# Attention and rail feed-forward layer on 8 cores: the first layer norm in a new order, rails combined beside pair 1, denominator sums one slot later

## The edit

Loads: x quarter 0 goes first on the SyncE queue, the constants behind it, quarter 2 waits for the first pair's query and key weights; the weight loads of pairs 0 and 1 wait for quarters 1 and 3 of x. The rail matrices are loaded after the norm, into other places. The rails are combined in eight units R at the head of pair 1's filling, emptied by VectorE, in place of the 32 groups at the start that ScalarE emptied.

Norm: ScalarE casts chunks 0 to 3 of each quarter (`casta`), VectorE chunks 4 to 7. VectorE takes the next quarter's variance before the last two `apply` steps. TensorE makes K, Q and both V units of a quarter behind the sums of the next one. ScalarE empties the first 14 of these units, with squares taken from PSUM.

Sequence 1 makes all K, then all Q, then all V, with SQ and BP inside V units. In both sequences the matmuls on `DS` move from three slots behind their first score to four.

```diff
@@ cols_of, Plan @@
-        for sp in range(4):
-            self.pre += [("K", 0, sp), ("V", 0, 2 * sp)] + [("V", 0, 2 * sp + 1)] * (sp < 3)
-        self.pre += [("Q", 0, sp) for sp in range(4)] + [("V", 0, 7), ("BP", 0)]
-        self.inner = {("Q", 0, 0): ("SK", 0), ("V", 0, 7): ("SQ", 0)}
+        if s == 0:
+            for sp in range(4):
+                self.pre += [("K", 0, sp), ("Q", 0, sp), ("V", 0, 2 * sp), ("V", 0, 2 * sp + 1)]
+            self.pre += [("BP", 0)]
+            self.inner = {("V", 0, 6): ("SK", 0), ("V", 0, 7): ("SQ", 0)}
+        else:
+            self.pre += [("K", 0, sp) for sp in range(4)] + [("Q", 0, sp) for sp in range(4)]
+            self.pre += [("V", 0, i) for i in range(8)]
+            self.inner = {("Q", 0, 0): ("SK", 0), ("V", 0, 0): ("SQ", 0), ("V", 0, 2): ("BP", 0)}
...
-        out = [(("K", p + 1, sp), 0) for sp in range(4)]
+        out = [(("R", i), 0) for i in range(8)] if s == 0 and p == 1 else []
+        out += [(("K", p + 1, sp), 0) for sp in range(4)]
...
+    FIRST = plans[0].pre[0:14]
...
-            pairs_in[n + 3].append(n)
+            pairs_in[n + 4].append(n)
@@ tensor @@
-            sem = g.eva if unit[0] == "M" else g.evd
+            sem = g.eva if unit[0] == "M" or (s == 0 and unit in FIRST) else g.evd
...
+            elif kind == "R":
+                if j == 0:
+                    pe.wait_ge(g.mk.sem, 16)
+                    pe.wait_ge(g.up.sem, 16)
+                G, t = 4 * unit[1] + j // 4, j % 4
+                ins = pe.matmul(out[32 * t:32 * t + 32, (j // 4) * 128:(j // 4) * 128 + 128],
...
-        for G in range(32):
-            if G >= 4:
-                pe.wait_ge(g.rail.sem, g.rail.at(G - 4))
-            for t in range(4):
-                ins = pe.matmul(bank(4 + G % 4)[32 * t:32 * t + 32, 0:128],
...
-                        for unit in plans[0].pre[3 * sp - 3:3 * sp]:
+                        for unit in plans[0].pre[4 * sp - 4:4 * sp]:
                             in_front(0, unit)
-                rest = plans[0].pre[9:]
+                rest = plans[0].pre[12:]
@@ scalar @@
-        for G in range(32):
-            act.wait_ge(g.comb.sem, g.comb.at(G))
-            act.copy(rails[:, G * 128:(G + 1) * 128], bank(4 + G % 4)[:, 0:128]).then_inc(g.rail.sem, g.rail.tick(G))
+        def first_unit(unit):
+            out = bank(plans[0].bank[unit])
+            act.wait_ge(g.unit.sem, g.unit.at(0, unit))
+            cut = slice(unit[2] * 512, (unit[2] + 1) * 512)
+            if unit[0] == "V":
+                act.activation(vst[0][:, cut], out, AF.Copy).then_inc(g.eva.sem, g.eva.tick(0, unit))
+            else:
+                act.activation((sqk if unit[0] == "K" else sqq)[:, cut], out, AF.Square)
+                act.activation((kT if unit[0] == "K" else qT)[0][:, cut], out, AF.Copy
+                               ).then_inc(g.eva.sem, g.eva.tick(0, unit))
...
                 for sp in range(4):
+                    src, xb, _, _, _ = first_buffers(sp)
+                    act.wait_ge(xl[sp].sem, 16)
+                    act.activation(xb[:, 0:4, :], src[:, 0:4, :], AF.Copy).then_inc(g.casta.sem, g.casta.tick(20 + sp))
+                    units = plans[0].pre[4 * sp - 8:4 * sp - 4] if sp >= 2 else []
+                    for unit in units[0:2]:
+                        first_unit(unit)
                     square(0, 20 + sp, 0, 8)
-                    if sp:
-                        rstd(0, 19 + sp)
+                    for unit in units[2:4]:
+                        first_unit(unit)
                     mean(0, 20 + sp, 2 * (sp % 2))
-                rstd(0, 23)
+                    rstd(0, 20 + sp)
+                for unit in FIRST[8:14]:
+                    first_unit(unit)
@@ vector @@
+            if sp >= 20:
+                c, n = 4, 4
             dve.tensor_copy(xb[:, c:c + n, :], src[:, c:c + n, :]).then_inc(g.cast.sem, g.cast.tick(s, sp, c + n - 1))
...
                 for sp in range(4):
                     cast(0, 20 + sp, 0, 8)
-                    if sp:
-                        for c in range(9):
-                            apply(0, 19 + sp, c)
-                        variance(0, 20 + sp, 2 * (sp % 2) + 1)
-                        for unit in plans[0].pre[3 * sp - 3:3 * sp]:
-                            evacuate(0, unit, plans[0].bank[unit])
-                    else:
-                        variance(0, 20, 1)
+                    for c in range(7 if sp else 0):
+                        apply(0, 19 + sp, c)
+                    variance(0, 20 + sp, 2 * (sp % 2) + 1)
+                    for c in range(7, 9 if sp else 0):
+                        apply(0, 19 + sp, c)
@@ gpsimd @@
-        gp.dma_start(makbuf[:], mkT).then_inc(g.mk.sem, 16)
-        gp.dma_start(upbuf[:], upT).then_inc(g.up.sem, 16)
...
+                else:
+                    gp.wait_ge(xl[3 if p else 1].sem, 16)
...
                         gp.wait_ge(g.ln.sem, g.ln.at(0, 23, 7))
+                        gp.dma_start(upbuf[:], upT).then_inc(g.up.sem, 16)
+                        gp.wait_ge(g.unit.sem, g.unit.at(0, ("SQ", 0)))
+                        gp.dma_start(makbuf[:], mkT).then_inc(g.mk.sem, 16)
@@ sync @@
-        for dst, src in ((masks, h_mask), (ones, h_ones), (ind, h_ind), (onesf, h_onesf), (sel, h_sel)):
-            sy.dma_start(dst[:], src.ap()).then_inc(g.cst.sem, 16)
         for sp in range(4):
+            if sp == 1:
+                for dst, src in ((ones, h_ones), (masks, h_mask), (ind, h_ind), (onesf, h_onesf), (sel, h_sel)):
+                    sy.dma_start(dst[:], src.ap()).then_inc(g.cst.sem, 16)
+            if sp == 2:
+                sy.wait_ge(wqk[0].sem, wqk[0].at(0, 0))
```

More of the change, by code:

```diff
@@ L43 @@
            "wqk0", "wqk1", "wv", "wo0", "wo1", "wo2",
-           "unit", "evd", "eva", "sqd", "selm", "bsq", "bias", "cast", "square", "mean", "var", "lgv", "rstd",
+           "unit", "evd", "eva", "sqd", "selm", "bsq", "bias", "cast", "casta", "square", "mean", "var", "lgv", "rstd",
            "nsub", "ln", "score", "expo", "mask", "dsum", "value", "dmm", "avc", "rlog", "rcp", "avt",
@@ L84, in cols_of @@
     kind = unit[0]
-    return {"V": [256] * 16, "SK": [128] * 4, "SQ": [128] * 4, "BP": [64]}.get(kind, [512] * 8)
+    return {"V": [256] * 16, "SK": [128] * 4, "SQ": [128] * 4, "BP": [64], "R": [128] * 16}.get(kind, [512] * 8)
 class Plan:
@@ L241, in emit_program @@
     avt = sb("avt", [128, 16384], BF16, O_SLOT).ap().rearrange("p (c t) -> p c t", c=8)
-    makbuf = sb("makbuf", [128, 1024], BF16, O_SLOT + 32768)
-    upbuf = sb("upbuf", [128, 4096], BF16, O_SLOT + 40960)
+    makbuf = sb("makbuf", [128, 1024], BF16, O_MISC + 6144)
+    upbuf = sb("upbuf", [128, 4096], BF16, O_X + 57344)
+    sqq = sb("sqq", [128, 2048], BF16, O_MISC + 4096)
     vst = [sb("vst%d" % i, [128, 4096], BF16, O_SLOT + 32768 + 8192 * i) for i in range(2)]
@@ L386, in piece @@
                 if j == 0:
-                    pe.wait_ge(g.sqd.sem, g.sqd.at(s, kind[1], p, 3))
-                ins = pe.matmul(out[32 * j:32 * j + 32, :], ind[:], sqk[:, j * 512:(j + 1) * 512],
+                    if (s, p) == (0, 0):
+                        emptied(0, (kind[1], 0, 3))
+                    else:
+                        pe.wait_ge(g.sqd.sem, g.sqd.at(s, kind[1], p, 3))
+                of = sqq if (s, p, kind) == (0, 0, "SQ") else sqk
+                ins = pe.matmul(out[32 * j:32 * j + 32, :], ind[:], of[:, j * 512:(j + 1) * 512],
                                 start=True, stop=True, tile_position=(0, 32 * j))
@@ L392, in piece @@
                 ins = pe.matmul(out[:, 0:16], onesf[:], selm[:], start=True, stop=True)
+            elif kind == "R":
[4 more added lines that the diff above has]
+                ins = pe.matmul(out[32 * t:32 * t + 32, (j // 4) * 128:(j // 4) * 128 + 128],
+                                makbuf[32 * t:32 * t + 32, 32 * G:32 * G + 32],
+                                upbuf[32 * t:32 * t + 32, 128 * G:128 * G + 128],
+                                start=True, stop=True, tile_position=(32 * t, 32 * t))
             elif kind == "O":
@@ L406, in piece @@
                 if kind == "M":
-                    pe.wait_ge(g.cast.sem, g.cast.at(s, sp, j))
+                    if sp >= 20 and j < 4:
+                        pe.wait_ge(g.casta.sem, g.casta.at(sp))
+                    else:
+                        pe.wait_ge(g.cast.sem, g.cast.at(s, sp, j))
                     ins = pe.matmul(out, ones[:], xb[:, j, :], start=(j == 0), stop=(j == 7))
@@ L421, in beside @@
                     pe.wait_ge(g.gelu.sem, g.gelu.at(0, 15, 7))
-                else:
-                    pe.wait_ge(g.rail.sem, g.rail.at(31))
             piece(s, unit, j, plans[s].bank[unit])
@@ L464, in rails_step @@
             ins.then_inc(g.zmm.sem, g.zmm.tick(s, u, r))
-        pe.wait_ge(g.mk.sem, 16)
-        pe.wait_ge(g.up.sem, 16)
-        for G in range(32):
-            if G >= 4:
```

(22 more changed lines are left out.)

## The computation

```python
def attn(x, w_q, w_k, w_v, w_o):
    q, k, v = (einsum('BSE,EHK->BSHK', x, w) for w in (w_q, w_k, w_v))
    logits = einsum('BSHK,BMHK->BSHM', q, k) / sqrt(64)
    probs = softmax(where(qpos >= mpos, logits, -inf), axis=3)   # causal
    return einsum('BSHK,EHK->BSE', einsum('BSHM,BMHK->BSHK', probs, v), w_o)

def ffn(x, rail_maker, rail_up_proj, w_cproj):        # 4 heads x 64 rails of width 16
    xr = x.reshape(b, t, 64, 16)
    y = einsum('btri,hrij->bthrj', xr, rail_maker)
    z = einsum('bthrj,hrkj->bthrk', y, rail_up_proj)
    return gelu(z.reshape(b, t, -1)) @ w_cproj.T

x = x + attn(layernorm(x), ...)
x = x + ffn(layernorm(x), ...)
```

## Baseline

| What | Value |
|---|---|
| three runs | 2975.88, 3026.93, 3438.68 us |
| the profiled execution's own time | 2976.23 us |
| its span on the slowest core (core 6) | 2974.4 us |
| spans of the eight cores | 2962.6 to 2974.4 us |
| busy: TensorE, VectorE, ScalarE | 2730.3, 1723.4, 1284.0 us (92%, 58%, 43%) |
| chain that ended last | TensorE 83%, VectorE 6%, issue 5%, ScalarE 3%, DMA 2% |
| busy in the first 130 us: TensorE, VectorE, ScalarE | 64.93, 68.33, 31.58 us, granted clock 0.83 |

### One profiled run, no edit

How to read it: one execution, slowest core, us unless ns; L and a number is a source line. 1 busy time by engine, 2 the same in 40 slices (tenths; PEclk the granted TensorE clock), 3 DMA queues, 4 the chain that set the end, 5 groups by cost and what they waited for, 6 DMA issues and landing times.

```text
span 2974.4 us, 45719 instructions; the slowest of 8 cores (2962.6 to 2974.4 us)
## 1 busy us (share of the span) xinstructions
PE 2730.3 (92%) x14492; PEld 1108.8 (37%) x14752; DVE 1723.4 (58%) x2841; ACT 1284.0 (43%) x1236; POOL 209.8 (7%) x308
## 2 busy tenths in 40 slices
PE   4698899886999999999989999989699999999999
PEld 2333333232444444444434333323244444444444
DVE  4666766466666667565545555545655464555544
ACT  3277677744323232322304777775442323223230
POOL 0011110000111111110020000000000000000002
PEclk8899999998999999999999999999899999999999
DMA  7354554303899999994471111230133333343346
GB/s 155 64 113 80 125 133 119 86 29 85 251 271 266 273 274 262 269 272 163 164 214 19 16 15 15 60 91 14 58 128 142 142 142 142 142 142 142 142 156 212
DMA packets 136050, 415.50 MB, mean 140 GB/s; under 512 B 42128, under 2 KB 60816, under 8 KB 107024
## 3 DMA queue, kind: packets, MB, share of 16 engines
q1 hardware_dynamic: 54928, 277.02, 27.4%
q0 software_dynamic: 80896, 135.55, 20.7%
HBM read 376.09 MB, written 88.08 MB: 156 GB/s over the span
## 4 chain that ended last, share of the span: by engine, by line
PE 83%; DVE 6%; issue 5%; ACT 3%; DMA 2%; DVEq 0%; ACTq 0%; SPq 0%; POOL 0%; POOLq 0%
PE PS L585 52%; PE PS L373 7%; PE PS L538 5%; PE PS L512 5%; PE PS L382 4%; PE PS L461 3%; PE PS L401 2%; PE PS L554 2%; DVE ln L782 1%; PE PS L544 1%; DMA x<-xt 1%; ACT EX L701 1%; DVE DS L932 1%; PE PS L408 1%; DMA wS<-pza 1%
## 5 line engine op out<-in xcount | busy, mean ns | idle before, releaser
L585 PE MATMUL PS<-slot,W 128*128 128x512 bf16 x7004 | 1587.5, 381 | 42.0 <-DVE slot L888 25.7
L585 PEld LDWEIGHTS PS<-slot,W 128*128 128x128 bf16 x7168 | 682.7, 98 | 883.2 <-issue 102.5
L964 DVE TENSOR_TENSOR x<-x,PS 128x512 f32<-128x512 f32 x896 | 611.4, 685 | 686.0 <-PE PS L585 685.4
L675 ACT ACTIVATE slot<-PS 128x2048 bf16<-128x2048 f32 x256 | 480.5, 1877 | 1086.6 <-PE PS L461 1086.5
L701 ACT ACTIVATE EX<-PS,bias 128x1024 bf16<-128x1024 f32 (+3 forms) x640 | 627.5, 987 | 269.4 <-PE PS L512 259.5
L888 DVE TENSOR_TENSOR slot<-slot,slot 128x2048 bf16<-128x2048 bf16 x256 | 311.1, 1218 | 0.4
L512 PE MATMUL PS<-qT,kT 64*128 64x512 bf16 (+3 forms) x1280 | 232.1, 359 | 11.5 <-ACT EX L701 10.3
L538 PE MATMUL PS<-EX,vst 128*64 128x512 bf16 (+3 forms) x1280 | 226.2, 375 | 8.9 <-DVE EX L920 8.4
L373 PE MATMUL PS<-ln,wks 128*128 128x512 bf16 x473 | 146.3, 404 | 47.3 <-DVE ln L782 30.4
L932 DVE TENSOR_TENSOR DS<-EX,EX 128x1024 bf16<-128x1024 bf16 x192 | 131.8, 686 | 30.0 <-ACT EX L701 18.8
L382 PE MATMUL PS<-wvs,ln 128*128 128x256 bf16 x1024 | 148.7, 279 | 0.0
(11 more groups left out here) (89 smaller groups left out, 1381.6 us busy)
## 6 DMA issues: line engine op xcount, KB each, us to landing
W<-wS SPq DMA_DIRECT2D x224, 1024.0 KB, 6.1
x<-xt SPq DMA_DIRECT2D x12, 2048.0 KB, 24.7
pwf<-wcp POOLq DMA_DIRECT2D x48, 512.0 KB, 9.2
wS<-pwf POOLq DMA_DIRECT2D x48, 512.0 KB, 11.7
wS<-pzf POOLq DMA_DIRECT2D x48, 512.0 KB, 8.2
y<-x POOLq DMA_DIRECT2D x64, 256.0 KB, 4.6
xs<-xt SPq DMA_DIRECT2D x4, 2048.0 KB, 11.2
pwa<-wcp POOLq DMA_DIRECT2D x16, 512.0 KB, 8.8
```

The source lines that it names most:

```text
L585: ins = pe.matmul(bank(e), W[k % 3][:, e * 1024 + j * 128:e * 1024 + j * 128 + 128], op[:, j * 512:(j + 1) * 512], start=(j == 0 and ph in ...
L675: act.activation(slot[where[u][blk]][:, (r % 2) * 2048:(r % 2) * 2048 + 2048], PS[:, 2048:4096], AF.Gelu).then_inc(g.gelu.sem, g.gelu.tick ...
L964: dve.tensor_tensor(to, to, bank(e), ALU.add).then_inc(g.add.sem, g.add.tick(s, u, idx))
```

## Measured

Faster: a run takes 2.6% less time than it did.

| What | Before | After |
|---|---|---|
| profiled execution's own time | 2976.23 us | 2897.86 us |
| its span on the slowest core | 2974.4 us | 2896.3 us (core 7) |
| spans of the eight cores | 2962.6 to 2974.4 us | 2879.8 to 2896.3 us |
| ratio of the runs | | 0.9735, 95% interval 0.9694 to 0.9777 |

The kernel became faster by 2.65%, some 79 us.

The account below looks back on a forecast made before the run. In the opening nothing was held saturated: TensorE waits for VectorE, which works in one order. 2976 - 27 (opening) + 7 (rails) - 24 (denominators) - 2 (sequence 1's opening) = 2930 us, range 2895 to 2972.

Parts of the forecast that it names:

- Mostly short of 2%: Whole kernel: a gain mostly under 2%; chances 0.3 faster by over 2%, 0.66 within 2%, 0.04 slower.
- The denominators: Attention: one slot more covers many of TensorE's 43.9 and 8.9 us of waits, part returning; 24 us gained.
- VectorE being behind: Attention: the waits for denominator sums are few and long because VectorE is behind, so one slot more covers many.
- The opening: Start to first score: the score comes at about 103 us instead of 129.99, 27 us less.
- First cast near 13 us: Opening: with x first on its queue, VectorE's first cast comes near 13 us; before, it waited until 26.23.
- first keys near 36: Opening: the first quarter's keys start near 36 us instead of 50.43, 14 us earlier.
- About 18 us a quarter: Opening: each quarter takes about 18 us instead of some 20.8, so the last keys start near 90 us.
- value units that wait for ScalarE to empty banks: Opening: TensorE's sums of a quarter stand behind such units; given with the estimate of about 18 us a quarter.
- half a cast and all emptyings together: Opening: VectorE loses half of each cast and all emptyings; no separate size given for either.
- The rails: Pair 1: the rails return where TensorE has little idle time; about 7 us come back as cost.
- The opening of sequence 1: Start of sequence 1: gives 2 us, its bound being hidden in the values.
- The way to the other side: Held quarter-2 load and late banks keep first score at 130 us, rails cost 12, denominator waits return fully: 2988 us.

## Afterwards

### Why the prediction was right in direction and too small

Main cause, shown by runs: the change makes two gains of about equal size that add up. Moving the matmuls on the summed denominators one slot later, alone in the old kernel, took it from 2976 to 2934 us; all the rest of the change without that slot took it to 2938; both together to 2898. Inside the rest, the largest part is that ScalarE instead of VectorE empties the first units of keys, queries and values from PSUM: with only that undone, the first exponential came 22.9 of its 37.8 us of gain later again, and the kernel took 2916.63 us.

**The sum.** 2930 us were predicted and 2898 measured, inside the range (2895 to 2972) by 3 us. "Mostly short of 2%" was wrong, with 2.65% measured and an interval wholly above 2%. Both gains came from where the forecast had put them, but four terms were mis-sized, and one thing had been put at nothing: TensorE's clock.

**The denominators, 24 us forecast, 40 measured.** This is the step that failed most: "I count 24 us" of 52.8 us of waits, the rest returning. With the slot alone moved, 49.9 us of waits came off and 21.8 returned, 14.6 of them at the copy of the value bank and the squares, which the forecast had not named. That is a net of 28, close to the forecast, but the time fell by 40. What the forecast left out is the clock. The time at the lower level (1.2 GHz), taken from the mean granted clock and the length of the stretch, fell from 30.7 to 13.7 us in the attention of sequence 0 and from 15.4 to 8.5 in that of sequence 1, 24 us in all. What such time costs is seen on eight matmuls of a key unit, first in the kernel before, then in the changed one (stretch, its length, busy time of TensorE, weight loads, VectorE, ScalarE and GpSimd, granted clock, DMA share and GB/s):

```profile
50.40:54.00 3.60, 3.57 (x9) 1.31 (x10) 0.48 (x1) 1.35 (x2) 0.00 (x0) 0.50 0.75 114
```

```profile
72.20:74.00 1.80, 1.80 (x9) 0.85 (x10) 1.70 (x4) 0.00 (x0) 0.00 (x0) 1.00 0.00 0
```

They took 3.57 us at a granted clock of 0.50 and 1.89 at 1.00, so 24 us less at the lower level are worth at most 12, by estimate.

The two parts can be counted on one core, core 3, over both attentions, which there became 36.6 us shorter. Counting each interval of over 0.6 us from one matmul's start to the next, less the 0.22 us of matmuls that follow at once, all waits, old and new, fell from 77.5 to 50.7 us: 26.8. The late denominator sums alone fell from 57.7 to 3.6, 54.1 less, where the rows of idle time show 47 less; the waits that came back were longer from start to start too. Outside these waits the time at the lower level fell from 32.9 to 17.9 us, of which half, 7.5, is an estimate of what it cost. That leaves 2.3 us. On the three other cores whose matmul records are complete in both traces (1, 5 and 7), which gained 39.1 to 50.7 us, the waits give 27.7 to 33.7, the clock 3.3 to 17.2, and 0.3 to 2.5 are left. So the waits gave 27 to 34 us where 24 were forecast, and on three of the four cores the larger part of what was missing is the clock.

**Why the waits were few.** "VectorE being behind" was right: at the start of a block its first addition stands behind the copy of the value bank (0.69 us), the emptying of a unit (0.69) and a square (0.42). On core 3 of the kernel before 47 of the 192 sums were late, 36 of them the first of a block. With one slot more 4 are late.

**The opening, 27 us forecast, 37.8 measured.** First cast near 13 us (12.48) and first keys near 36 (35.14) were right. "About 18 us a quarter" failed: the keys followed by 22.1, 15.0 and 10.8 us, 16.0 in the mean. The reason given, value units that wait for ScalarE to empty banks, occurred once, 4.00 us in the first quarter, while ScalarE stood waiting for quarter 2 of x:

```profile
41.31 1.91 ACT L708 ACTIVATE ln<-x 128x2048 bf16<-128x2048 f32 x1 [6.74 <-DMA x<-xt]
```

And the last quarter has no sums of a next one in front of it. The way from the last keys to the first score was 11.3 us instead of 13.

**What in the opening gave it.** Undoing one thing at a time moved the first exponential back: the emptying by ScalarE 22.9 us, the order of loads 5.1, the half cast 0.3, where two kernels with the same opening differed by 2 (92.5 and 94.5). The forecast spoke of half a cast and all emptyings together; it was the emptyings, and of those less the 3.6 us of work per quarter than the 5.6 to 7.2 us that VectorE, taking its work in order, waits for TensorE's units. The remaining 9 to 10 us (rails and their loads out of the start, variance ahead of the last apply steps, queries made earlier) were not taken apart, and parts undone singly need not add up.

**The rails, 7 us forecast.** Pair 1's stretch, from its first exponential to that of pair 2 (medians of each core's own), took 58.4 us before and 61.3 with the rails in it and the denominator sums left at three slots: 2.9. With four slots it took 56.5 without the rails and 60.2 with them: 3.7, though the cores lie between 59.9 and 65.4. So the term was less than forecast; why was not tested.

**The opening of sequence 1, 2 us forecast, 3.4 measured**, from the last addition of sequence 0 to the first exponential of sequence 1: 46.3 us before, 42.9 after.

**The way to the other side** did not occur: the held load of quarter 2 did cost VectorE 6.3 us, but the order of loads gave 5.1 us net, and the denominators' waits came back by less than half.

### What to carry to other kernels

An engine that takes its work in order pays for emptying a bank with its wait for the producer as well as with the instructions' own time (here 5.6 to 7.2 us a quarter beside 3.6): give the emptying to an engine that has nothing urgent behind it, and count that wait in the gain. Where waits repeat at the same place of each block, look at what stands ahead of the awaited instruction in its engine's order; here one slot of delay covered nearly the whole backlog, though waits elsewhere returned. Price TensorE's waits from start to start, the returning ones too, and look at the granted clock around them: in these attentions it was worth an estimated 3 to 17 us a core beside the waits.

### What was not expected of the hardware

Removing some 47 waits a core, about half of them 1.0 to 1.4 us long, also cut the time at the lower clock in the two attentions from 46 to 22 us (medians of the cores, with the slot alone moved). With the rest of the change in place the slot cut it from 36 to 21.

Loads issued together delay each other: the query and key weights of the first two pairs, 256 KB a load, landed in 4.6 and 6.7 us (medians) in the changed kernel, and in 19.8 and 26.5 us when all loads were issued at the start beside 8 MB of x. How much of that is sharing the DMA engines with x and how much is waiting behind the other weights on their own queue was not separated.
